# Last row block of a four-layer graph network: its rows stand twice, and two rounds of products replace three

**Profile.** How to read it: one execution, slowest core, us unless ns; L and a number is a source line. 1 busy time by engine, 2 the same in 40 slices (tenths; PEclk the granted TensorE clock), 3 DMA queues, 4 the chain that set the end, 5 groups by cost and what they waited for, 6 DMA issues and landing times.

```text
span 386.6 us, 7550 instructions
## 1 busy us (share of the span) xinstructions
PE 374.3 (97%) x2548; PEld 345.0 (89%) x2548; DVE 341.1 (88%) x774; ACT 248.8 (64%) x516; POOL 130.0 (34%) x140
## 2 busy tenths in 40 slices
PE   7999999999999999999999999999999999989884
PEld 6888889999999999999999988898888898989884
DVE  5899899899896697999899879989987998898994
ACT  2544599989778566787778697223432576367882
POOL 1272011101210143333223010025100499369992
PEclk9999999999999999999999999999999999999998
DMA  8996034334100001000000000000000000010011
GB/s 252 364 384 203 0 83 83 58 67 73 22 3 0 2 2 46 12 1 2 3 0 2 2 2 0 2 1 2 0 2 0 3 0 3 0 56 1 3 55 36
DMA packets 11790, 17.63 MB, mean 46 GB/s; under 512 B 843, under 2 KB 7391, under 8 KB 11753
## 3 DMA queue, kind: packets, MB, share of 16 engines
q1 hardware_dynamic: 9736, 12.96, 9.8%
q0 software_dynamic: 1472, 3.67, 5.1%
q10 hardware_dynamic: 544, 0.52, 0.4%
HBM read 12.10 MB, written 1.39 MB: 35 GB/s over the span
## 4 chain that ended last, share of the span: by engine, by line
PE 75%; issue 8%; POOL 7%; DVE 6%; ACT 3%; DVEq 0%; POOLq 0%
PE ps L1676 11%; PE ps L1681 11%; PE ps L1677 10%; PE ps L348 8%; PE ps L349 8%; PE ps L350 8%; PE ps L1594 4%; PE ps L1906 3%; PE ps L1907 3%; POOL raw_a L522 3%; POOL raw_b L522 2%; PE ps L1555 2%; PE ps L1700 1%; ACT p_lo L874 1%; DVE z_buf L1455 1%
## 5 line engine op out<-in xcount | busy, mean ns | idle before, releaser
L1676 PE MATMUL ps<-v_hi,p_hi 128*128 128x258 f32 (+3 forms) x242 | 64.2, 296 | 0.3 <-DVE x_sb L1026 0.2
L1677 PE MATMUL ps<-v_lo,p_hi 128*128 128x258 f32 (+3 forms) x242 | 61.0, 281 | 0.0
L1676 PEld LDWEIGHTS ps<-v_hi,p_hi 128*128 128x128 f32 (+3 forms) x242 | 44.6, 184 | 2.4 <-issue 0.8
L1677 PEld LDWEIGHTS ps<-v_lo,p_hi 128*128 128x128 f32 (+3 forms) x242 | 44.7, 185 | 0.5
L415 POOL TENSOR_TENSOR mr_all<-mr_all,mhalf 128x4 f32<-128x4 f32 (+1 forms) x12 | 13.8, 1148 | 85.6 <-DVE mr_all L921 85.6
L1681 PE MATMUL ps<-v_hi,p_lo 128*128 128x258 f32 (+3 forms) x242 | 39.9, 283 | 0.8 <-DVE p_lo L1203 0.8
L1008 DVE TENSOR_TENSOR s_sb<-s_sb,ps 128x512 f32<-128x512 f32 (+3 forms) x63 | 38.4, 610 | 0.8 <-PE ps L1663 0.7
L472 POOL TENSOR_TENSOR mid_lo<-adjT_sb,mid_hi 128x512 fp32r<-128x512 f32 (+2 forms) x16 | 21.8, 1365 | 49.8 <-ACT mid_hi L718 49.8
L1681 PEld LDWEIGHTS ps<-v_hi,p_lo 128*128 128x128 f32 (+3 forms) x242 | 32.5, 185 | 1.0 <-DVE p_lo L1203 1.0
L1676 PE MATMUL ps<-big_hi,mid_hi 128*128 128x258 f32 (+3 forms) x121 | 31.8, 294 | 0.0
L1963 PE MATMUL ps<-big_hi,p_lo 128*128 128x256 f32 (+3 forms) x121 | 30.9, 287 | 0.3 <-ACT p_lo L874 0.3
(11 more groups left out here) (259 smaller groups left out, 1195.8 us busy)
## 6 DMA issues: line engine op xcount, KB each, us to landing
adjT_sb<-in_adjT_dram SPq DMA_DIRECT2D x1, 2816.0 KB, 16.5
adjT_sb<-in_adjT_dram SPq DMA_DIRECT2D x3, 768.0 KB, 10.1
adjT_sb<-in_adjT_dram SPq DMA_DIRECT2D x1, 1815.0 KB, 20.8
counts<-nz POOLq DMA_DIRECT2D x5, 338.5 KB, 3.6
counts<-nz_more POOLq DMA_DIRECT2D x5, 338.5 KB, 3.7
out_dram<-x_sb SPq DMA_DIRECT2D x10, 128.0 KB
x_sb<-in_x_dram SPq DMA_DIRECT2D x2, 256.0 KB, 3.6
x_sb<-in_x_dram SPq DMA_DIRECT2D x1, 512.0 KB, 4.0
```

What stands on the lines that cost most here:

```text
L1676: pe.matmul(out_ap, left_[0][0:k, n % RING, mine], right_[0][0:k, j, 0:cols_], start=(j == 0), stop=False)
L1677: pe.matmul(out_ap, left_[0][0:k, n % RING, mine], right_[1][0:k, j, 0:cols_], start=False, stop=False)
```

**Starting point.**

| what | value |
|---|---|
| time, median of three | 388.26 us |
| profiled execution: its time, its span | 388.36 us, 386.6 us |
| TensorE matmul (PE) busy | 374.3 us (97%), 2548 |
| VectorE (DVE) busy | 341.1 us (88%), 774 |
| ScalarE (ACT) busy | 248.8 us (64%), 516 |
| GpSimd (POOL) busy | 130.0 us (34%), 140 |
| chain that ended last, by engine | PE 75%, issue 8%, POOL 7%, DVE 6%, ACT 3% |
| granted TensorE clock | 0.996 of full speed |

**Reference program.**

```python
h = relu(layernorm(x))                                   # ahead of each layer
# layer 0
attn = softmax(q @ k.T / 16 + adj + adj);            x = x + attn @ v
# layer 1
e = where(adj != 0, exp(-leaky_relu(s_left[:, None] + s_right[None, :], 0.01)), 0)
x_a = (e / (e.sum(1, keepdims=True) + 1e-5)) @ (h @ W_sa)
x_b = adj @ (h @ W_gcnb) + b_gcnb
x = x + sigmoid(attn_a * x_a + attn_b * x_b)
# layer 2
x = x + ((adj != 0) @ (h @ W + b)) / deg[:, None]
# layer 3
S = adj + eye; h3 = h @ W3
att = softmax(where(S > 0, h3 @ U @ h3.T, -inf));    x = x + (S * att) @ h3
```

**Modification.** The last block has 74 rows and 54 of padding. Its last 52 rows now stand a second time in rows 74 to 125 (`KEYS` = 126) of `adj`, of the turned features, and so of scores and weights. On the right side of the sums the second copy holds the low part of those 52 rows, so that one matmul over 126 rows gives high by high and 52 rows of high by low. The other 22 rows of high by low join the third product: ScalarE copies the high weights of the first 22 rows (`ONCE`) to rows 96 to 117 of the low weights' buffer, and `tail_lo` holds high values in rows 0 to 73 and low values of the first 22 in rows 96 to 117. DMAs on the SP queue move those right sides. This is done for all twelve last-block tiles: three in layer 0, six in layer 1, three in layer 3. The turn of the last block in layers 0, 1 and 3 gets two more matmuls, which make the doubled columns. The bias row of `x_b`, which stood in row 74, moves to rows 126 and 127.

```diff
+TWICE = 52
+ONCE = LAST - TWICE
+KEYS = LAST + TWICE
+SHIFTED = slice(96, 96 + ONCE)
+DOUBLED = [("0", 10), ("0", 21), ("0", 32), ("b", 10), ("a", 10), ("b", 21), ("a", 21), ("b", 32), ("a", 32)] + [("3", n) for n in (10, 21, 32)]
...
+            def fill_values(made, cols_):
+
+                sp.wait_ge(made, NB)
+                sp.dma_start(f(v_hi[LAST:KEYS, NB - 1, 0:cols_]), f(v_lo[ONCE:LAST, NB - 1, 0:cols_])).then_inc(v_fill, 16)
+                sp.dma_start(f(tail_lo[0:LAST, 0, :]), f(v_hi[0:LAST, NB - 1, :])).then_inc(v_fill, 16)
+                sp.dma_start(f(tail_lo[SHIFTED, 0, :]), f(v_lo[0:ONCE, NB - 1, :])).then_inc(v_fill, 16)
...
                 act.activation(ring(p_hi, n), slot(n), ACT.Exp, scale=2.0).then_inc(phi, 1)
                 act.activation(slot(n), slot(n), ACT.Exp, scale=2.0).then_inc(pf[0], 1)
+                if n % NB == NB - 1:
+                    act.wait_ge(phi, n + 1)
+                    act.activation(shifted(p_lo, n), f(ring(p_hi, n))[0:ONCE, :], ACT.Copy).then_inc(twice_set, 1)
...
-                act.activation(adj_ring(at[0], n), adj_tile_b(n), ACT.Copy).then_inc(ahi, 1)
+                act.activation(at[0][:, n % RING, 0:CW[n // NB]], adj_rows(n, P), ACT.Copy).then_inc(ahi, 1)
+                if n % NB == NB - 1:
+                    act.activation(shifted(at[1], n), adj_rows(n, ONCE), ACT.Copy).then_inc(twice_set, 1)
...
+                if b == NB - 1:
+                    for c in range(C):
+                        ins = pe.matmul(turned(b, layer)[:, c, LAST:KEYS], z_buf[0:LAST, b % 4, c * P:(c + 1) * P],
+                                        ident[0:LAST, ONCE:LAST], start=True, stop=True)
                 ins.then_inc(zt, 1)
...
+            def weighted_last(kind, n, banks, left_, right_, cols_, before_lo):
+
+                gi = n // NB
+                for u in range(2):
+                    if u:
+                        before_lo()
+                        pe.wait_ge(twice_set, doubled(kind, n))
+                    k = right_[u].shape[0]
+                    for b in blocks(gi):
+                        mine = slice((b % PER) * P, (b % PER) * P + rows(b))
+                        ins = pe.matmul(ps[0:rows(b), banks[b % PER], 0:cols_], left_[u][0:k, n % RING, mine],
+                                        right_[u][:, 0:cols_], start=False, stop=(u == 1))
+                return ins
...
+                if n % NB == NB - 1:
+                    pe.wait_ge(v_fill, 48)
+                    pe.wait_ge(pads_set, 3)
+                    weighted_last("0", n, B0.sums, (p_hi, p_lo), (v_hi[0:KEYS, NB - 1, :], tail_lo[0:96 + ONCE, 0, :]), W,
+                                  lambda: pe.wait_ge(plo, n + 1)).then_inc(agg[0], 1)
+                else:
...
+                    if twice:
+                        pe.matmul(sum3(b), p_lo[0:KEYS, n % RING, mine], g[0][0:KEYS, j, 0:D], start=False, stop=False)
+                        continue
                     pe.matmul(sum3(b), p_lo[0:k, n % RING, mine], g[0][0:k, j, 0:D], start=(j == 0 and (gi == 2 or b % 2 == 0)),
                               stop=False)
                     pe.matmul(sum3(b), p_lo[0:k, n % RING, mine], g[1][0:k, j, 0:D], start=False, stop=False)
...
+                if twice:
+                    pe.wait_ge(twice_set, doubled("3", n))
```

More of the change, by code:

```diff
@@ L41, in rows, with keys, doubled @@
     return LAST if b == NB - 1 else P
+def keys(b):
+    return KEYS if b == NB - 1 else P
+def doubled(kind, n):
+    return DOUBLED.index((kind, n)) + 1
 def blocks(g):
@@ L181, in graph_layers_kernel @@
         rb = sb("rb", [P, NB])
[L183 to L184 removed]
+        hT0 = [t[:, 0:C * (N + TWICE)].rearrange("p (c n) -> p c n", c=C) for t in (big_hi, big_lo)]
+        hT3 = [t[:, :, :].rearrange("p b w -> p (b w)")[:, 0:C * (N + TWICE)].rearrange("p (c n) -> p c n", c=C) for t in (v_hi, v_lo)]
         g = [t[:, :].rearrange("p (b w) -> p b w", w=W) for t in (big_hi, big_lo)]
@@ L204, in slot @@
         def slot(n):
-            return s_sb[0:rows(n % NB), n % SLOTS, 0:CW[n // NB]]
+            return s_sb[0:keys(n % NB), n % SLOTS, 0:CW[n // NB]]
         def slot3(n):
             k = n % SLOTS3
-            return (s_sb[:, k, :] if k < SLOTS else more[:, k - SLOTS, :])[0:rows(n % NB), 0:CW[n // NB]]
+            return (s_sb[:, k, :] if k < SLOTS else more[:, k - SLOTS, :])[0:keys(n % NB), 0:CW[n // NB]]
         def sum1(n):
-            return s_sb[0:rows(n % NB), 7 + n % RAMPS, 0:CW[n // NB]]
+            return s_sb[0:keys(n % NB), 7 + n % RAMPS, 0:CW[n // NB]]
         def full3(n):
-            return w_full[n % RING][0:rows(n % NB), 0:CW[n // NB]]
+            return w_full[n % RING][0:keys(n % NB), 0:CW[n // NB]]
         def sum3(b):
@@ L221, in ring, with own, shifted, adj_rows @@
         def ring(t, n):
+            return t[0:keys(n % NB), n % RING, 0:CW[n // NB]]
+        def own(t, n):
             return t[0:rows(n % NB), n % RING, 0:CW[n // NB]]
+        def shifted(t, n):
+            return t[SHIFTED, n % RING, 0:CW[n // NB]]
         def adj_tile(n):
             gi, j = n // NB, n % NB
[L226 to L234, removed]
+            return adjT_sb[0:keys(j), j, gi * BANK:gi * BANK + CW[gi]]
+        def adj_rows(n, r):
             gi, j = n // NB, n % NB
-            return adjT_sb[0:rows_b(j), j, gi * BANK:gi * BANK + CW[gi]]
+            return adjT_sb[0:r, j, gi * BANK:gi * BANK + CW[gi]]
         def mask_tile(n):
@@ L269, in h_block @@
         def h_block(b, layer):
-            return [t[:, :, b * P:b * P + rows(b)] for t in (hT3 if layer == 3 else hT0)]
+            return [t[:, :, b * P:b * P + keys(b)] for t in (hT3 if layer == 3 else hT0)]
         ps = ctx.enter_context(nc.psum_tensor("ps", [P, 8, BANK], F32))
@@ L312, in graph_layers_kernel @@
             sem(n) for n in ("g_mm", "ghi", "glo", "h_mm", "h1hi", "h1lo", "sx_set"))
-        left_mm, left_set, half_add, row_hi, row_lo = (sem(n) for n in ("left_mm", "left_set", "half_add", "row_hi", "row_lo"))
+        left_mm, left_set, row_hi, row_lo = (sem(n) for n in ("left_mm", "left_set", "row_hi", "row_lo"))
         right_set, el_set, el_eps = sem("right_set"), sem("el_set"), sem("el_eps")
@@ L433, in _ @@
             pool.wait_ge(row_in, 16)
-            pool.tensor_scalar(bv_row, bv_row, 0.5, None, ALU.add).then_inc(half_add, 1)
-            pool.wait_ge(half_add, 1)
+            pool.tensor_scalar(bv_row, bv_row, 0.5, None, ALU.add).then_inc(bv_add, 1)
+            pool.wait_ge(bv_add, 1)
             for b in range(NB):
@@ L471, in adj_lo @@
                     pool.wait_ge(h_mm, 2 * n + 2)
-                pool.tensor_tensor(adj_ring(at[1], n), adj_tile_b(n), f(adj_ring(at[0], n)), ALU.subtract).then_inc(alo_odd, 1)
+                pool.tensor_tensor(own(at[1], n), adj_rows(n, rows(n % NB)), f(own(at[0], n)), ALU.subtract).then_inc(alo_odd, 1)
             sides(0)
@@ L496, in plus_eye @@
                                    ALU.add).then_inc(eye_add, 1)
+                if b == NB - 1:
+                    pool.wait_ge(eye_add, NB)
+                    again = adjT_sb[64:KEYS, b, b * P + ONCE:N]
+                    pool.tensor_tensor(again, again, ident[64:KEYS, LAST:KEYS], ALU.add).then_inc(eye_add, 1)
+                    pool.wait_ge(eye_add, NB + 1)
             norm(2, 2)
@@ L521, in add_total @@
                     pool.wait_ge(tot_add, 10 * gi + j - 1)
-                    pool.tensor_tensor(r, r, slot3(n), ALU.add).then_inc(tot_add, 1)
+                    pool.tensor_tensor(r, r, slot3(n)[0:rows(j), :], ALU.add).then_inc(tot_add, 1)
             for n in range(NT):
@@ L546, in h_full @@
                     act.wait_ge(s_mm[0], NT)
-                act.activation(h_mid[:, b, :, 0:rows(b)], turned(b, 1)[:, :, 0:rows(b)], ACT.Relu).then_inc(h_set, 1)
+                act.activation(h_mid[:, b, :, 0:keys(b)], turned(b, 1)[:, :, 0:keys(b)], ACT.Relu).then_inc(h_set, 1)
             def z2(b):
@@ L566, in h_hi @@
                 act.wait_ge(zt, turns_before(layer) + b + 1)
-                act.activation(h_block(b, layer)[0], turned(b, layer)[:, :, 0:rows(b)], ACT.Relu).then_inc(hhi, 1)
+                act.activation(h_block(b, layer)[0], turned(b, layer)[:, :, 0:keys(b)], ACT.Relu).then_inc(hhi, 1)
             def t_hi_part(gi, a, parts=(0, 1)):
@@ L632, in h1_hi @@
                 bank = item_bank("h", b)
-                act.activation(sx[0:rows(b), b, :], ps[0:rows(b), bank, D:WA], ACT.Copy).then_inc(sx_set, 1)
+                act.activation(sx[0:keys(b), b, :], ps[0:keys(b), bank, D:WA], ACT.Copy).then_inc(sx_set, 1)
                 act.wait_ge(agg[0], 2 * NB + b + 1)
@@ L725, in exp1 @@
                 act.wait_ge(right_set, j // PER + 1)
-                bias = minus_r[0:rows(j), j:j + 1]
+                bias = minus_r[0:keys(j), j:j + 1]
                 act.activation(ring(p_hi, n), sum1(n), ACT.Exp, bias=bias, scale=SLOPE - 1.0).then_inc(e_hi, 1)
```

(93 more changed lines are left out.)

61 lines of the change are left out of this document (44 added, 17 removed).

**Predicted.** TensorE was taken to bound the kernel where most of the change acts. Savings, turns and moved waits summed as 388.3 - 3.9 - 0.3 + 0.8 + 0.4 = 385.3 us, range 384.0 to 387.2 us.

**Outcome.** Change in run time: +0.29%.

The kernel got slower: 389.38 us (389.16 to 389.69, 7 runs) against 388.26 us (388.12 to 388.43, 7 runs), a ratio of 1.0029 (95% interval 1.0020 to 1.0039): 0.3%, small but clear of the noise. The profiled execution took 389.16 us with a span of 387.2 us, against 388.36 and 386.6 us.

A forecast was written before the change was run, and what follows sets the result against it.

The forecast's parts named there:

- The copies were counted as free: ScalarE's twelve copies, about 0.45 us each for 330 columns: no cost, given ScalarE's idle time and VectorE's subtraction alongside.
- The saving: Last-block tiles: 33 matmuls removed in layers 0 and 1 should give -3.9 us, layer 3's eleven -0.3 us.
- The price of a matmul: Consecutive matmuls of a sum start 0.12 us apart, so 44 removed ones save about 5.2 us of TensorE.
- The busy share of TensorE: Layers 0 and 1: TensorE busy 39.79 of 40 and 30.00 of 30 us, the chain running along its matmuls.
- the first two groups: Layer 3's first two column groups: eight saved matmuls mostly become waiting, as the chain runs through GpSimd's running totals.
- The turns: Last-block turns: six more matmuls of 52 columns at an estimated 0.13 us each, +0.8 us.
- Waits moved forward: In the sums, the second product starts 0.48 us sooner after the first; 0.4 us added for waits.
- The way to the other side that was named: Copies delay exponentials TensorE awaits, VectorE can't catch up: +6 us against 3.4 saved, 390.9 us; slower by over 0.2%: 0.10.
- 126 rows cost a matmul no more than 74: In the sums, consecutive matmuls start 0.12 us apart, whatever number of rows they contract.

**Why the prediction was wrong.**

The prediction was 385.3 us, with a range of 384.0 to 387.2 us, 3.0 us faster; measured was 389.38 us, 1.1 us slower. The main cause of the outcome: what the change adds to the path, 3.8 us, is more than what the 44 removed matmuls give, 2.7 us. The largest added part is ScalarE's twelve copies, 1.74 us: without them alone the kernel took 387.64 us.

- **The copies were counted as free**, because ScalarE had 4.2 us of 40 and 7.8 us of 30 idle and each copy runs beside VectorE's subtraction. This step failed, and it is the largest miss. The step looked at who awaits the copy, and TensorE does not lose by that: with the copies in place and TensorE not waiting for them the kernel took 389.65 us. It had to look at what stands behind the copy in ScalarE's order, and at who awaits that: exponentials and high parts, for which VectorE now waited 0.2 to 0.9 us. In layer 1's window VectorE was busy for 29.47 of 30 us after the change, with hardly any time to catch up. Only four of the twelve copies did this, at 0.4 to 0.5 us each; with those four dropped the kernel took 387.61 us. Put right alone, this term would have moved the forecast to 387.0 us, still faster than before; the other misses had to come on top.
- **The saving was put at 3.9 us in layers 0 and 1 and 0.3 us in layer 3, and measured 2.72 us in all**, with the 44 matmuls left out and nothing added (385.60 us). The price of a matmul, 0.12 us, was right. What failed is that the 33 removed matmuls of layers 0 and 1 should all reach the end: by the traces they brought 1.8 us. The busy share of TensorE (39.79 of 40, 30.00 of 30) was taken to mean that every matmul there is on the path. At changes of column group TensorE needs PSUM banks that VectorE or ScalarE empty at the same moment, and three times a saving of 0.48 us became a wait of 0.35 to 0.5 us. In layer 3 it was said that the first two groups bring nothing and the end at most 0.3 us; by the traces the first group brought about 0.45 us, the second none, the end about 0.35 us. The Trainium skill's page "Perfetto Trace Analysis", section "Identifying the Most-Contended Engine", says that matmul busy share is not a good measure of how close TensorE is to its roofline, the limit of its speed, because pipelined matmuls look smaller in a trace. No run here tests that reason; what this case adds is that at 97% busy, 5.2 us of matmuls were worth 2.7 us.
- **The turns**, six more matmuls of 52 columns, were put at 0.13 us each, +0.8 us. The mechanism was right and the size off: without them the kernel took 388.17 us, so they cost 1.21 us, 0.2 us each. The estimate scaled a 128-column turn down to 52 columns, but each of these products stands in the trace as two matmuls.
- **Waits moved forward**, since TensorE reaches the third product 0.48 us sooner, were put at 0.4 us. They are part of what the kernel with the 44 matmuls left out measures, so the forecast of the saving after them was 3.8 us, against 2.72 us.
- **The rest of the change had no term.** Without copies and turns the kernel took 386.44 us, 0.84 us more than with the 44 matmuls left out alone. About 0.3 us of that lies outside the span, and about 0.3 us came where one operation of VectorE became two in layer 0; both are read from traces and were not tested by runs of their own, and the remainder is open.
- **The way to the other side that was named**, copies in front of exponentials that can't be caught up, at 0.5 us each, was nearly the right mechanism. Its price of 6 us took all twelve as exposed where four were.
- That 126 rows cost a matmul no more than 74 held: in the kernel before, matmuls over 74 rows start 0.12 us apart (183.83 to 184.79 us, eight of them); in the kernel after, four over 126 rows start at 79.44 us and the next four at 79.92 us, 0.12 us each. The Trainium skill's page "TensorE: Matmul & The Clock Gate", section "Step-by-step: what each phase is for", says of the weight load that its time goes by the number of columns and that the row count does not matter. The traces agree: a load of 74 rows by 128 columns and one of 126 by 128 last 0.19 us each, one of 128 by 74 0.14 us.

**What to carry to other kernels.**

Price an added instruction on a half-idle engine by what stands behind it in that engine's order, and by whether the engine that awaits this can catch up, not by the idle share: here four of twelve copies cost 0.4 to 0.5 us each and eight cost nothing, on an engine that was 64% busy. Before work is moved off a busy engine, leave the work out and run that: here it showed that 5.2 us of matmuls are worth 2.7 us, which is all that the replacement may cost. Three times in this kernel a saving just ahead of a hand-over of PSUM banks was lost, because the engine that empties them was no earlier.

**What the runs showed of the hardware.**

- A ScalarE copy of 22 partitions by 512 columns takes 0.63 us, one of 128 partitions 0.62 us: fewer rows saved nothing.
- A float32 product of 52 columns stands in the trace as two matmuls with a weight load of 0.19 us for each, and a pair of such products starts at 143.18 us and the next matmul at 143.56 us, 0.19 us for each product. That is more than a turn of 128 columns beside it (two from 142.96 to 143.18 us, 0.11 us each): the count of columns did not price it.
